# Routing and row scatters of a sorted expert stage moved into the attention stage before it

## The edit

Routing becomes an object whose four engine programs are called at the end of each step of the wide attention. It handles a group of four tiles at a time, behind the tiles that the attention has finished: statistics from step 4 on, then normal rows, transposes and logits, picks, ranks and places. Each expert now has a region of 2048 rows of the sorted buffer for itself, so that a place depends only on the tiles before it; the block table, which gives each block its expert and its first row, is made after the last group. The scatters of a tile begin at step 12, one tile a step. The attention runs 20 steps; what belongs to steps 20 to 27 (the last group's rows, logits, picks and places, and the scatters of the last eight tiles) is done at the head of the sorted stage. The prefilled sorted buffer grows from 4992 to 17280 rows. The attention loops are written out in full. The transposed probabilities pass through one PSUM bank in two halves, since the other bank goes to the router. The attention's weights, formerly loaded long before, are loaded while the rows ahead of that attention are normalised, with a stage that waits for them. The first four experts' weights are loaded during the attention. In the expert loop the batches have four row buffers instead of three, each is read by three transfers whose source rows come from the table, and TensorE waits for each expert's weights in turn.

```diff
-def rotate(eng, step, lags=LAGS):
-    for t in range(4):
-        step(t, t, t // TPB)
-    with eng.Fori(1, TILES // 4) as i:
-        for r in range(4):
-            step(i * 4 + r, r, i * 2 + r // TPB)
-    for t in range(TILES, TILES + lags):
+def rotate(step, lags=LAGS):
+    for t in range(TILES + lags):
         step(t, t % 4, t // TPB)
 def live(t, lag):
-    return not isinstance(t, int) or 0 <= t - lag < TILES
+    return 0 <= t - lag < TILES
...
+REGION = B * S
+SORTED_ROWS = SORT_E * REGION + (SORT_E - 1) * P
...
+def keep_busy(nc, bank, ones, times):
+    for _ in range(times):
+        nc.tensor.matmul(bank[:, :].rearrange("p (a c) -> p a c", c=P), ones,
+                         ones.unsqueeze(1).broadcast_to([P, 4, P]), start=True, stop=True)
+class Router:
+    STEPS = 8
+    AFTER = 4
...
+    def first_pool(self, pool):
+        for k in range(PICKS):
+            last = self.nc.gpsimd.iota(self.rows[k][:, :, D + 1].bitcast(U32), [[P, TILES]], base=k * B * S,
+                                       channel_multiplier=1)
+        last.then_inc(self.dest_ready, 1)
+    def first_dve(self, dve):
+        self.nc.vector.tensor_scalar(self.base[:, :], self.sort["rank"], -float(REGION), float(SORT_E * REGION),
+                                     ALU.mult, ALU.add)
+    def dve(self, dve, t):
+        nc = self.nc
+        if 4 <= t < TILES + 4:
+            dve.drain()
+            nc.vector.bn_stats(self.stats[:, t - 4, :], self.x[:, t - 4, :])
+        if t % 4 == 3 and 7 <= t < TILES + 4:
+            self.variance(dve, (t - 7) // 4)
+        if t % 4 == 0 and 8 <= t < TILES + 8:
+            self.normal_rows(dve, (t - 8) // 4)
+        if t % 4 == 2 and 10 <= t < TILES + 8:
+            self.pick(dve, (t - 10) // 4)
+        if t % 4 == 3 and 11 <= t < TILES + 8:
+            self.places(dve, (t - 11) // 4)
+        if t == TILES + 7:
+            self.block_table(dve)
+    def variance(self, dve, g):
+        nc, h = self.nc, self.tiles(g)
+        dve.drain()
...
+        nc.vector.tensor_tensor(self.var[:, h], self.ssq[:, h], self.dif2[:, h], ALU.add).then_inc(self.var_ready, 1)
+    def normal_rows(self, dve, g):
+        nc, h = self.nc, self.tiles(g)
+        dve.wait_ge(self.root_ready, g + 1)
+        nc.vector.tensor_tensor(self.half[:, h], self.root[:, h], self.root[:, h], ALU.mult)
...
+        for t in range(h.start, h.stop):
+            last = nc.vector.tensor_scalar(self.rows[0][:, t, 0:D], self.x[:, t, :], self.mean[:, t:t + 1],
+                                           self.rstd[:, t:t + 1], ALU.subtract, ALU.mult)
+        last.then_inc(self.normed, 1)
+    def pick(self, dve, g):
+        nc, h = self.nc, self.tiles(g)
+        dve.wait_ge(self.logits_done, g + 1)
+        nc.vector.tensor_copy(self.flat(self.L, g), self.ps[:, 0:GROUP * SORT_E])
+        dve.drain()
+        for t in range(h.start, h.stop):
+            nc.vector.max(self.best[:, t, :], self.L[:, t, :])
+        dve.drain()
+        nc.vector.tensor_tensor(self.apart[:, h], self.best[:, h, 1], self.best[:, h, 0], ALU.subtract)
+        for t in range(h.start, h.stop):
+            nc.vector.max_index(self.who[:, t, :], self.best[:, t, :], self.L[:, t, :])
+        dve.drain()
+        nc.vector.tensor_copy(self.whof[:, h, :], self.who[:, h, 0:PICKS])
+        dve.drain()
+        for k in range(PICKS):
+            nc.vector.tensor_tensor(self.picked[:, h, k, :],
+                                    self.whof[:, h, k].unsqueeze(2).broadcast_to([P, GROUP, SORT_E]),
+                                    self.sort["number"].unsqueeze(1).broadcast_to([P, GROUP, SORT_E]), ALU.is_equal)
+        dve.drain()
+        nc.vector.tensor_tensor(self.chosen[:, h, :], self.picked[:, h, 0, :], self.picked[:, h, 1, :], ALU.add)\
+            .then_inc(self.picks_ready, 1)
+    def places(self, dve, g):
+        nc, h, E = self.nc, self.tiles(g), SORT_E
+        n = GROUP * E
+        dve.wait_ge(self.ranked, g + 1)
+        nc.vector.tensor_tensor(self.place[:, h, :], self.ps[:, n:2 * n].rearrange("p (t e) -> p t e", e=E),
+                                self.base[:, :].unsqueeze(1).broadcast_to([P, GROUP, E]), ALU.add)
+        nc.vector.tensor_reduce(self.count[:, :], self.ps[:, 2 * n:3 * n].rearrange("p (t e) -> p e t", e=E), X, ALU.add)
+        dve.wait_ge(self.share_ready, g + 1)
+        nc.vector.tensor_scalar(self.half[:, h], self.apart[:, h], 1.0, None, ALU.add)
+        dve.drain()
+        for k in range(PICKS):
+            nc.vector.tensor_tensor(self.picked[:, h, k, :], self.picked[:, h, k, :], self.place[:, h, :], ALU.mult)
+        nc.vector.tensor_tensor(self.base[:, :], self.base[:, :], self.count[:, :], ALU.add)
+        nc.vector.reciprocal(self.rows[0][:, h, D], self.half[:, h])
+        dve.drain()
+        for k in range(PICKS):
+            nc.vector.tensor_reduce(self.slot[:, h, k], self.picked[:, h, k, :], X, ALU.add)
+        nc.vector.tensor_tensor(self.rows[1][:, h, D], self.rows[0][:, h, D], self.apart[:, h], ALU.mult)
+        dve.drain()
+        nc.vector.tensor_copy(self.index[:, h, :], self.slot[:, h, :]).then_inc(self.index_ready, 1)
+    def block_table(self, dve):
...
+    def act(self, act, t):
+        nc = self.nc
+        if t % 4 == 0 and 8 <= t < TILES + 8:
+            g = (t - 8) // 4
+            h = self.tiles(g)
+            act.wait_ge(self.var_ready, g + 1)
+            nc.scalar.activation(self.root[:, h], self.var[:, h], ACT.Ln)
+            act.drain()
+            nc.scalar.activation(self.root[:, h], self.root[:, h], ACT.Exp, scale=-0.5).then_inc(self.root_ready, 1)
+        if t % 4 == 1 and 9 <= t < TILES + 8:
+            g = (t - 9) // 4
+            act.wait_ge(self.turned, g + 1)
+            nc.scalar.activation(self.zT[:, g * 512:(g + 1) * 512], self.ps[:, :], ACT.Copy).then_inc(self.z_out, 1)
+            h = self.tiles(g)
+            nc.scalar.activation(self.rows[1][:, h, 0:D], self.rows[0][:, h, 0:D], ACT.Copy).then_inc(self.copied, 1)
+        if t % 4 == 3 and 11 <= t < TILES + 8:
+            g = (t - 11) // 4
+            h = self.tiles(g)
+            act.wait_ge(self.picks_ready, g + 1)
+            nc.scalar.activation(self.apart[:, h], self.apart[:, h], ACT.Exp).then_inc(self.share_ready, 1)
+    def pe(self, pe, t):
+        nc, E = self.nc, SORT_E
+        n = GROUP * E
+        if t % 4 == 1 and 9 <= t < TILES + 8:
+            g = (t - 9) // 4
+            pe.wait_ge(self.normed, g + 1)
+            if g > 0:
+                pe.wait_ge(self.index_ready, g)
+            for j in range(GROUP):
+                last = nc.tensor.transpose(self.ps[:, j * P:(j + 1) * P], self.rows[0][:, g * GROUP + j, 0:D], self.ident)
+            last.then_inc(self.turned, 1)
+        if t % 4 == 2 and 10 <= t < TILES + 8:
+            g = (t - 10) // 4
+            pe.wait_ge(self.z_out, g + 1)
+            for j in range(GROUP):
+                tile = g * GROUP + j
+                last = nc.tensor.matmul(self.ps[:, j * E:(j + 1) * E], self.zT[:, tile * P:(tile + 1) * P],
+                                        self.gate_w, start=True, stop=True)
+            last.then_inc(self.logits_done, 1)
+        if t % 4 == 3 and 11 <= t < TILES + 8:
+            g = (t - 11) // 4
+            pe.wait_ge(self.picks_ready, g + 1)
+            cells = self.flat(self.chosen, g)
+            nc.tensor.matmul(self.ps[:, 2 * n:3 * n], self.sort["ones"], cells, start=True, stop=True)
+            nc.tensor.matmul(self.ps[:, n:2 * n], self.sort["upper"], cells, start=True, stop=False, skip_group_check=True)
+            for j in range(1, GROUP):
+                last = nc.tensor.matmul(self.ps[:, n + j * E:2 * n], self.sort["ones"], cells[:, 0:n - j * E],
+                                        start=False, stop=j == GROUP - 1, skip_group_check=True)
+            last.then_inc(self.ranked, 1)
+    def pool(self, pool, t):
+        if t < 12:
+            return
+        g, tile = (t - 12) // 4, t - 12
+        if t == 12:
+            pool.wait_ge(self.prefilled, 16)
+            pool.wait_ge(self.dest_ready, 1)
+        if t % 4 == 0:
+            pool.wait_ge(self.index_ready, g + 1)
+            pool.wait_ge(self.copied, g + 1)
+        for k in range(PICKS):
+            self.nc.gpsimd.indirect_dma_start(
+                out=self.sorted_dram, out_offset=bass.IndirectOffsetOnAxis(ap=self.index[:, tile, k:k + 1], axis=0),
+                in_=self.rows[k][:, tile, :], in_offset=None, bounds_check=SORTED_ROWS - 1, oob_is_err=False)\
+                .then_inc(self.scattered, 16)
...
@@ -541,7 +815,9 @@
         pT = [m.sb(f"pT{i}", [P, 8, P]) for i in range(2)]
         ps_q = m.ps("ps_q", 1024)
         ps_s = m.ps("ps_s", 1024)
-        ps_t = m.ps("ps_t", 1024)
+        ps_t = m.ps("ps_t")
+        if router is not None:
+            router.bank(m.ps("ps_n"))
...
-                    wait(pe, pT_ready, t - 3)
-                    tile = sm[(r - 3) % 4]
```

(188 more changed lines are left out.)

191 lines of the change are left out of this document (120 added, 71 removed).

## The computation

```python
    def _L1_xattn_ref(q_hidden_inputs, k_hidden_inputs, v_hidden_inputs, mask, wq, bq, wk, bk, wv, bv, wo, bo):
        import jax, jax.numpy as jnp
        import numpy as np
        HIDDEN = 128
        NUM_HEADS = 16
        DK = 64
        DV = 64
        NEG_INF = -1000000000.0
        q = jnp.einsum('bsd,hdk->bhsk', q_hidden_inputs, wq) + bq[None, :, None, :]
        k = jnp.einsum('bsd,hdk->bhsk', k_hidden_inputs, wk) + bk[None, :, None, :]
        v = jnp.einsum('bsd,hdv->bhsv', v_hidden_inputs, wv) + bv[None, :, None, :]
        scores = jnp.einsum('bhsk,bhtk->bhst', q, k) / jnp.sqrt(jnp.float32(DK))
        scores = jnp.where(mask[:, None, :, :], scores, NEG_INF)
        attn = jax.nn.softmax(scores, axis=-1)
        out = jnp.einsum('bhst,bhtv->bhsv', attn, v)
        B, H, Sq, Dv = out.shape
        out = jnp.transpose(out, (0, 2, 1, 3)).reshape(B, Sq, H * Dv)
        return out @ wo + bo
    def _L1_ffn_ref(x, gate_w, w1, w3, w2):
        import jax, jax.numpy as jnp
        import numpy as np
        TOP_K = 2
        logits = jnp.einsum('btd,de->bte', x, gate_w)
        probs = jax.nn.softmax(logits, axis=-1)
        expert_weights, expert_indices = jax.lax.top_k(probs, TOP_K)
        expert_weights = expert_weights / expert_weights.sum(-1, keepdims=True)
        E = w1.shape[0]
        out = jnp.zeros_like(x)
        for i in range(E):
            wi = jnp.where(expert_indices == i, expert_weights, 0.0).sum(-1)
            h = jax.nn.silu(jnp.einsum('btd,df->btf', x, w1[i])) * jnp.einsum('btd,df->btf', x, w3[i])
            out = out + jnp.einsum('btf,fd->btd', h, w2[i]) * wi[..., None]
        return out
...
    x = x + _L0_xattn_ref(...); x = x + _L0_ffn_ref(...)
    x = x + _L1_xattn_ref(_layernorm(x, axis=-1), ctx_1024, ctx_1024, mask_BxSxS2_bk1, ...)
    x = x + _L1_ffn_ref(_layernorm(x, axis=-1), L1_ffn_gate_w, L1_ffn_w1, L1_ffn_w3, L1_ffn_w2)
    x = x + _L2_xattn_ref(...); x = x + _L2_ffn_ref(...)
    x = x + _L3_xattn_ref(...); x = x + _L3_ffn_ref(...)
```

## The kernel as it stood

| | us |
|---|---|
| median of 3 runs | 1599.47 (1589.01 to 1602.52) |
| the profiled execution | 1598.73 |
| its span in the trace | 1596.8 |
| PE busy in the span | 1283.8 (80%) |
| DVE busy | 1024.7 (64%) |
| ACT busy | 734.5 (46%) |
| POOL busy | 620.8 (39%) |

### One profiled run, no edit

How to read it: one execution, slowest core, us unless ns; L and a number is a source line. 1 busy time by engine, 2 the same in 40 slices (tenths; PEclk the granted TensorE clock), 3 DMA queues, 4 the chain that set the end, 5 groups by cost and what they waited for, 6 DMA issues and landing times. The chain is left out here.

```text
span 1596.8 us, 24399 instructions
## 1 busy us (share of the span) xinstructions
PE 1283.8 (80%) x7148; PEld 1032.2 (65%) x7148; DVE 1024.7 (64%) x2047; ACT 734.5 (46%) x1260; POOL 620.8 (39%) x598
## 2 busy tenths in 40 slices
PE   4896669997997899721997499699946659999997
PEld 2673459987664599720886267588833438787875
DVE  3885678887324276660665466677768767667675
ACT  2443446665332554430654254455523325455553
POOL 1311634431000133245233131389844116676665
PEclk9996779999898899955999599699976669999998
DMA  3500011110000000131111100133202025343333
GB/s 89 143 0 1 0 41 36 39 39 5 1 0 0 20 1 0 60 112 55 35 48 32 44 1 0 45 97 97 95 19 103 1 60 125 109 130 115 126 115 104
DMA packets 69931, 85.64 MB, mean 54 GB/s; under 512 B 14282, under 2 KB 40269, under 8 KB 69850
## 3 DMA queue, kind: packets, MB, share of 16 engines
q1 hardware_dynamic: 67250, 79.94, 17.3%
q0 software_dynamic: 2272, 4.24, 0.8%
q10 hardware_dynamic: 336, 0.59, 0.2%
HBM read 69.98 MB, written 8.92 MB: 49 GB/s over the span
## 5 line engine op out<-in xcount | busy, mean ns | idle before, releaser
L2356 POOL TENSOR_TENSOR e_h<-e_h,e_gate 128x512 f32<-128x512 f32 x128 | 187.8, 1484 | 145.8 <-DVE e_h L2408 89.9
L2413 DVE TENSOR_TENSOR e_h_low<-e_h,e_h_high 128x512 fp32r<-128x512 f32 x132 | 117.8, 893 | 75.6 <-ACT e_h_high L2343 75.4
L2343 ACT ACTIVATE e_h_high<-e_h 128x512 fp32r<-128x512 f32 x132 | 83.5, 633 | 97.8 <-POOL e_h L2356 90.1
L228 PE MATMUL n_ps_t<-ident,n_zn 128*128 128x128 f32 x128 | 34.4, 433 | 90.5 <-DVE n_zn L167 82.7
L2408 DVE TENSOR_TENSOR e_h<-e_s,e_ps_b 128x512 f32<-128x512 f32 x132 | 89.4, 678 | 13.1 <-ACT e_s L2328 8.7
L1001 PE MATMUL u_ps_o<-u_vaug,u_pT 128*128 128x72 f32 x768 | 96.9, 269 | 0.0
L1001 PEld LDWEIGHTS u_ps_o<-u_vaug,u_pT 128*128 128x128 f32 x768 | 93.3, 192 | 0.0
L2328 ACT ACTIVATE e_s<-e_ps_a 128x512 f32<-128x512 f32 x132 | 77.7, 589 | 31.5 <-PE e_ps_a L1364 28.4
L228 PEld LDWEIGHTS n_ps_t<-ident,n_zn 128*128 128x128 f32 x128 | 23.9, 224 | 98.2 <-DVE n_zn L167 78.3
L932 POOL TENSOR_TENSOR u_kbd<-u_keys,groupmask 96x512 fp32r<-96x512 f32 x60 | 62.8, 1067 | 62.4 <-DMA u_keys<-s_k 37.2
L1028 ACT ACTIVATE u_sm<-u_sm 128x512 f32<-128x512 f32 x96 | 60.6, 631 | 54.5 <-DVE u_sm L1060 53.9
(11 more groups left out here) (439 smaller groups left out, 3901.3 us busy)
## 6 DMA issues: line engine op xcount, KB each, us to landing
e_gate<-gates_by_expert SPq DMA_DIRECT2D x256, 128.0 KB, 3.0
e_gate<-gates_by_expert SPq DMA_DIRECT2D x32, 256.0 KB, 3.4
w_raw<-in_L1w SPq DMA_DIRECT2D x24, 256.0 KB, 4.2
u_qs<-s_q SPq DMA_DIRECT2D x16, 192.0 KB, 2.6
u_keys<-s_k SPq DMA_DIRECT2D x8, 384.0 KB, 3.5
w_w<-in_L2w SPq DMA_DIRECT2D x24, 128.0 KB, 2.7
sorted<-blank SPq DMA_DIRECT2D x1, 2535.0 KB, 17.6
e_zb<-sorted SPq DMA_DIRECT2D x13, 195.0 KB, 2.5
```

Source lines behind the costliest of these rows:

```text
L2343: nc.scalar.activation(h_parts[k % 3][0][:, :], h[k % 3][:, :], ACT.Copy).then_inc(high_ready, 1)
L2356: nc.gpsimd.tensor_tensor(h[c % 3][:, :], h[c % 3][:, :], gate[pair % SLOTS][:, :], ALU.mult)\
L2413: nc.vector.tensor_tensor(h_parts[k % 3][1][:, :], h[k % 3][:, :], h_parts[k % 3][0][:, :], ALU.subtract).then_inc(low_ready, 1)
```

## Measured

Change in run time: -1.5%.

The changed kernel takes 1574.14 us, the median of 4 runs (1573.47 to 1575.76). Measured beside it, the kernel before takes 1600.68 us, now the median of 4 runs. The ratio is 0.985, with a 95% interval of 0.980 to 0.990: faster by about 26 us, where 1570 was forecast.

The account below looks back on a forecast made before the run. The prediction took 85.4 us with TensorE nearly idle between attention and first expert matmul as the target, and TensorE and VectorE nearly full in the attention: 1599.5 - 51 + 18 + 4 = 1570 us, range 1548 to 1591.

Parts of the forecast that it names:

- Half of the scatters off the chain: Between attention and first expert matmul: sixteen of 32 scatters remain, eight under the short-operation chain, the last eight taking 12 us more.
- The head after the change: From the attention's last addition to the first expert matmul: 34 us instead of 85.4, saving 51 us.
- the read back: At the head, after the scatters: reading and turning the first batch takes 6 us, as before.
- VectorE's low parts and the table: At the head, before splitting the first batch: VectorE makes eight low parts of about 1.9 us each and the table.
- The chain that it put at 13 us: At the head: the last group's rows, logits, picks and places, nearly the whole chain of short VectorE operations, 13 us.
- The attention's extra: In the attention: added routing work and halved transposes, with TensorE and VectorE nearly full, make it 18 us longer.
- The attention's weights loaded just in time: Ahead of the attention: loading 2 MB of weights just in time and the extra stage cost 4 us.
- Written-out loops, larger prefill: Loops written out count as nothing; the larger prefill of the sorted buffer hides in the early stages.

## Afterwards

### Why the forecast came out right, and where its terms were off

**The main cause.** The kernel is faster because most of the routing and half of the scatters no longer stand between the attention and the first expert matmul. That stretch went from 85.4 to 40.5 us. The attention that now carries this work went from 127.5 to 151.7 us, so the net is 21 us, and with 2 us off the expert loop it is all of what the traces show (1596.8 to 1571.9) but 2.2 us, which lie ahead of the normalisation before the attention. With all routing and scatters called after the attention and everything else changed alike, the kernel took 1592.1 us against 1574.1, timed separately: streaming is worth about 18 us of the 26. In the traces, from the normalisation ahead of the attention to the one after the experts, it is 16.7 us of 22.6 (372.4 and 355.7, 378.3 before). The head of that same kernel, with nothing streamed, was still 9.2 us shorter than before; its first scatter started 15.7 us behind the attention and not 30.1. The likely reason is the region for each expert, with which a scatter need not wait for the last group; this was not tried by itself.

**Half of the scatters off the chain: right.** The forecast left sixteen of the 32 at the head. With the routing streamed but all 32 scatters issued at the head, the head took 63.1 us instead of 40.5 and the kernel 1597.1 us, beside 1599.2 for the kernel before (one run each). Scatters are 1.28 us apart at best. Without moving them the routing's move is worth nothing: its trace is 3.3 us longer, from the normalisation ahead of the attention to the one after the experts, than with neither moved. The routing has to run in the attention so that scatters can, and the scatters bring the gain.

**The head after the change, 34 us forecast, 40.5 measured: the term that was mis-sized.** The forecast priced a scatter at 1.5 us, an average of the profile before, had them end 25 us behind the attention, gave 6 us to the read back, and let VectorE's low parts and the table set the first matmul. The chain that it put at 13 us took 13.9. In fact the scatters set the first matmul. The first started 4.2 us behind the attention, the sixteen took 27.8 us and ended at 32.0, and from there to the first matmul it was another 8.4 us, where the kernel before took 6.3. VectorE had finished its low parts 5.6 us before the first batch arrived at 729.85. The 1.5 us was an average over scatters that mostly take 0.97 us plus a pause of 0.30, a few of up to 1.95 us, and a single one of 6.60 us, which the profile before already had at 700.60, where VectorE began the same low parts. The changed kernel has one of 6.98 us at 710.12, again from the moment when VectorE runs four pairs of subtractions back to back until they are over. With the low parts written as zeros by ScalarE instead, every scatter took 0.97 us, and the head took 33.7 us (one run). That this is the forecast's 34 is chance: the scatters ended 24.9 us behind the attention, as forecast, but the first matmul waited 8.8 us for the read back and not for VectorE. Each batch is now read by three transfers whose source rows come from the table; whether that makes the 2 us more was not tried. The Trainium skill, page "SBUF — State Buffer", section "SBUF: two separate sides", describes an exclusive lock on a port pair that VectorE and GpSimd share; an instruction of VectorE with two on-chip inputs takes it only against a GpSimd operation that reads on-chip memory. It also says that GpSimd, which writes the descriptors of its own transfers, is kept from doing so while VectorE runs in a mode that uses both ports. By the lock a scatter would be held to the end of the one VectorE instruction that came first. The trace agrees that it is held, and not on how long: the scatter at 710.12 began under the first of eight instructions, which ended at 710.44, and ended at 717.10, 0.85 us after the eighth. One that began just after a single pair had begun took 1.98 us, and one that began just before a pair 0.97. Another took 0.97 us though it began 0.01 us after a subtraction. That the subtractions hold the scatter is shown by the run without them; that this lock is how they do it is not.

**The attention's extra, 18 us forecast, 24.2 measured: right in kind, wrong in where it falls.** The forecast spread it over the steps by the work added. Without any router step the attention took 132.1 us, so 4.6 us belong to the halves of the transposes and the other small edits together. Behind the full pipeline the seven tiles that carry routing steps take 60.1 us instead of 52.8; VectorE's free time absorbs most of their work, as was said. But from the addition of tile 11 on the kernel takes 31.0 us instead of 16.0. There the attention's own work thins out, and TensorE stands idle for 7.9 us where it had 1.5. Its longest waits from 570 to 692 us in the changed kernel are these (total, times, longest):

```profile
PE t_ps_t L879 <- ACT t_pT L935: 8.0, 5, 2.2
PE t_ps_n L516 <- DVE w_chosen L413: 3.0, 1, 3.0
```

The first is the wait for ScalarE to copy a half of the transposed probabilities, the second the wait for the router's picks. Of the 8.0 us, 4.1 lie in the end, of which 2.3 are there without any router step too; the other 3.9 are two waits behind the full pipeline, which the kernel without router steps does not have. The clock falls among these waits. Four transposes after a wait of 2.17 us still take 0.66 us, as at the full clock, and the router's four after the next pause take 1.11, where they take 0.66 with the clock kept up:

```profile
669.74 0.66 PE L879 MATMUL t_ps_t<-ident,t_sm 128*128 128x128 f32 x4 [2.17 <-ACT t_pT L935]
671.12 1.11 PE L502 MATMUL t_ps_n<-ident,w_rows 128*128 128x128 f32 x4 [0.72 <-DVE w_rows L390]
```

The last 16 output matmuls take 3.6 us instead of 2.0. With spare matmuls in those waits the granted clock stayed at 1.00 (0.78 without), and the attention took 5.5 us less. The Trainium skill, page "TensorE: Matmul & The Clock Gate", section "Part 1: The HAM clock gate", gives the two levels as 1.2 and 2.4 GHz; 3.56 against 2.03 us for the same 16 matmuls agrees with a fall to the lower one for most of them (the granted clock over them was 0.54). With the third group's routing taken out of this end the attention took 139.4 us, but the head grew by the same 12 us, and the kernel stayed at 1575.3 us.

**The attention's weights loaded just in time, 4 us forecast, 0.1 measured.** The normalisation and the projections took 31.4 us in place of 31.3; the transfers hid behind the normalisation. The cause of the expert loop's 2.0 us, counted as nothing, was not tried.

**The total was nearer than its terms, and that is luck.** The head saved 6.1 us less than forecast and the attention cost 6.2 more. Against these 12.3 us stand 3.9 from the weights, 2.0 from the expert loop and the 2.2 ahead of the normalisation, so the total missed by 4.

**Written-out loops, larger prefill: counted as nothing, and nothing is shown.** The prefill's transfer takes 45.6 us instead of 17.6 in the early stages, where nothing waits for it. The start of the normalisation moved by 2.2 us, but runs of the changed code differ by as much among themselves (508.1 to 511.0).

### What to carry to other kernels

A chain of short operations that moves behind a full pipeline costs little there (here 7 us for seven tiles), but where the pipeline drains the engines wait for it (12 us for one group), and part of that price is a clock that falls in the waits; price the end of the stage apart from its steps. A queue's mean duration should not be used before its longest member has been looked for in the timeline: here one scatter of 32 held 6 us more than the others, it moved with its cause, and it lay on the chain in both kernels. When a head is made of two kinds of work, ask what the other one alone would still take: streaming the routing without the scatters was worth nothing.

### What was not expected of the hardware

- A GpSimd scatter that starts under a run of VectorE subtractions of two on-chip operands waits for the whole run, 6.98 us with eight instructions that follow each other without a pause, and not for one of them; with the subtractions gone every scatter took 0.97 us. The sixteen scatters issued during the attention, beside other VectorE work, took 0.97 to 1.20 us.
- Eight spare matmuls of 512 columns ahead of the expert loop (3.57 us, against 1.89 for eight like them at the full clock, done 1.5 us before the first batch arrived) left the first expert matmuls at a granted clock of 0.52 over 3.4 us, as in the kernel before, which has none (0.54 over 3.6 us).
